# Gates applied to expert rows in their slot, and the last sum of a layer by identity matmuls

### What does this kernel compute?

```python
x = _layernorm(x + attention(x))          # GLA, 4 heads, chunks of 64
x = _layernorm(x + _moe(x, router_w, w_in, b_in, w_out, b_out))

def _moe(x2, ...):
    probs = softmax(x2 @ router_w); top_p, top_e = top_k(probs, 2)
    # (token, expert) pairs sorted by expert: se, sp (gate), st (token)
    h = gelu(xd @ w_in[e] + b_in[e])      # for the rows of expert e
    y = h @ w_out[e] + b_out[e]
    y = y * sp[:, None]
    out = zeros.at[st].add(y)             # every token gets two rows
```

### What was edited?

- `gates` builds for each token a row of 8 values, the gate of each expert or zero. ACT's queue stores it (32 bytes a token) behind the token's row in xrow, which grows from 2048 to 2080 bytes. A slot's gather brings it along, and DVE picks the slot's expert with a one-hot row (`OH`, built in `token_rows`) before it evicts the transposed rows.
- The output bias is added in PSUM. ACT then copies PC and PD to the bf16 row buffer, scaled by the gate; the store, and the next slot's output matmuls, wait for that copy.
- At the end PE forms x + y0 + y1 with six matmuls by the identity in one of three PSUM pairs; the two for x are queued one tile ahead. DVE takes mean and variance from PSUM with bn_stats and bn_aggr, and both halves are normalised from PSUM.

```diff
@@ -78,7 +81,7 @@
     wout_h = din("wout", [NE * 128, 8192])
     wit = nc.dram_tensor("wit", [NE * 128, WROW], BF16, kind="Internal").ap()
     wot = nc.dram_tensor("wot", [NE * 128, WROW], BF16, kind="Internal").ap()
-    xrow = nc.dram_tensor("xrow", [2048, 1024], BF16, kind="Internal").ap()
+    xrow = nc.dram_tensor("xrow", [2048, XROWF], F32, kind="Internal").ap()
     yrow = nc.dram_tensor("yrow", [NS * 128, 1024], BF16, kind="Internal").ap()
     out_h = nc.dram_tensor("out", [2048, 1024], F32, kind="ExternalOutput").ap()
 
@@ -236,6 +240,8 @@
         def x_chunk(n, c):
             return xpt[:, n * 1024 + c * 128:n * 1024 + c * 128 + 128]
 
+        CP = [[PA[:, 0:512], PA[:, 512:1024]], [PB[:, 0:512], PB[:, 512:1024]], [PC[:, :], PD[:, :]]]
+
         def win_of(j, col, width):
             base = ORDER[j] * LANE + col
             return BIG[:, base:base + width]
@@ -270,13 +276,13 @@
             preload(e, 1, WROW, wot)
             preload(e, 2, 0, wit)
             e.wait_ge(s["v_xp"], NT - 1)
-            e.dma_start(out=xrow[cs(NT - 2), :], in_=xpt[:, cs(NT - 2, 1024)]).then_inc(s["d_xr"], 16)
+            e.dma_start(out=xrow[cs(NT - 2), 0:512], in_=xpt[:, cs(NT - 2, 1024)].bitcast(F32)).then_inc(s["d_xr"], 16)
             e.wait_ge(s["v_xp"], NT)
-            e.dma_start(out=xrow[cs(NT - 1), :], in_=xpt[:, cs(NT - 1, 1024)]).then_inc(s["d_xr"], 16)
+            e.dma_start(out=xrow[cs(NT - 1), 0:512], in_=xpt[:, cs(NT - 1, 1024)].bitcast(F32)).then_inc(s["d_xr"], 16)
             e.wait_ge(s["p_wo"], 2 * NT)
             preload(e, 2, WROW, wot)
             for j in range(NS):
-                e.wait_ge(s["v_y"], j + 1)
+                e.wait_ge(s["a_y"], j + 1)
                 e.dma_start(out=yrow[cs(CHUNK[j]), :], in_=YB[j % 2]).then_inc(YSS[j % 2], 16)
             for t in range(NT):
                 e.wait_ge(s["v_cx"], t + 1)
@@ -367,11 +373,13 @@
 
             def gather_x(j):
                 e.indirect_dma_start(
-                    out=XG[j % 10], out_offset=None, in_=xrow,
+                    out=XG[j % 10].bitcast(F32), out_offset=None, in_=xrow,
                     in_offset=bass.IndirectOffsetOnAxis(ap=TK[:, CHUNK[j]:CHUNK[j] + 1], axis=0)).then_inc(XGS[j % 10], 16)
 
             e.wait_ge(s["v_disp"], 1)
             e.wait_ge(s["d_xr"], 16 * NT)
+            for i in range(8):
+                e.wait_ge(s[f"d_g8{i}"], 32)
             e.wait_ge(s["v_xp"], NT)
             e.wait_ge(s["p_wo"], 2 * NT)
             for j in range(4):
@@ -399,7 +408,7 @@
             e.wait_ge(s["v_yp"], 1)
             for t in range(NT):
                 if t >= 4:
-                    e.wait_ge(s["v_cr"], t - 3)
+                    e.wait_ge(s["p_c"], t - 3)
                 for k in range(2):
                     e.indirect_dma_start(
                         out=YG[k][t % 4], out_offset=None, in_=yrow,
@@ -750,13 +759,39 @@
                 e.wait_ge(s[f"d_wo{ORDER[j]}"], 16 * (STEP[j] + 1))
                 e.wait_ge(s["a_ht"], j + 1)
                 if j > 0:
-                    e.wait_ge(s["v_y"], j)
+                    e.wait_ge(s["a_y"], j)
                 for c in range(8):
                     hc = HT[:, cs(c)]
                     e.matmul(PC[:, :], hc, wout_of(j, c * 1024, 512), start=(c == 0), stop=(c == 7))
                     i = e.matmul(PD[:, :], hc, wout_of(j, c * 1024 + 512, 512),
                                  start=(c == 0), stop=(c == 7))
                 i.then_inc(s["p_y"], 1)
+
+            def add_x(t):
+                if t < 2:
+                    e.wait_ge(s["v_hb"], NS)
+                elif t == 2:
+                    e.wait_ge(s["a_y"], NS)
+                else:
+                    e.wait_ge(s["v_cx"], t - 2)
+                    e.wait_ge(s["a_cx"], t - 2)
+                for half in range(2):
+                    e.matmul(CP[t % 3][half], idbf[:, :], xpt[:, t * 1024 + half * 512:t * 1024 + half * 512 + 512],
+                             start=True, stop=False)
+
+            def add_y(t):
+                for k in range(2):
+                    e.wait_ge(s[f"d_yg{k}{t % 4}"], 16 * (t // 4 + 1))
+                    for half in range(2):
+                        i = e.matmul(CP[t % 3][half], idbf[:, :], YG[k][t % 4][:, cs(half, 512)],
+                                     start=False, stop=(k == 1))
+                i.then_inc(s["p_c"], 1)
+
+            add_x(0)
+            for t in range(NT):
+                add_y(t)
+                if t + 1 < NT:
+                    add_x(t + 1)
 
         def act_engine(e):
             def softplus(n):
@@ -868,6 +903,11 @@
                 e.wait_ge(s["v_mx"], r + 1)
                 e.activation(ex8[:, :], mx8[:, :], AF.Exp, bias=nmx[:, 0:1],
                              accum_out=sm[:, 0:1]).then_inc(s["a_ex"], 1)
+
+            def gate_row(t):
+                e.wait_ge(s["v_g8"], t + 1)
+                e.dma_start(out=xrow[cs(t), 512:XROWF],
+                            in_=G8[:, cs(t % 8, 8)]).then_inc(s[f"d_g8{t % 8}"], 16)
 
             for n in range(NPRE):
                 q_out(n, 0)
@@ -917,10 +957,23 @@
                     silu(n, 3)
                 if t > 0:
                     gate_exp(t - 1)
+                if t > 1:
+                    gate_row(t - 2)
             sumsq(NT - 1)
             rstd(NT - 1)
+            gate_row(NT - 2)
             lg_out(NT - 1)
             gate_exp(NT - 1)
+            gate_row(NT - 1)
+            def y_out(j):
+                e.wait_ge(s["v_gsl"], j + 1)
+                e.wait_ge(s["v_y"], j + 1)
+                if j >= 2:
+                    e.wait_ge(YSS[j % 2], 16 * (j // 2))
+                g = gsl[:, j % 4:j % 4 + 1]
+                e.activation(YB[j % 2][:, 0:512], PC[:, :], AF.Copy, scale=g)
+                e.activation(YB[j % 2][:, 512:1024], PD[:, :], AF.Copy, scale=g).then_inc(s["a_y"], 1)
+
             for j in range(NS):
                 e.wait_ge(s["v_hb"], j + 1)
                 if j >= 2:
@@ -930,29 +983,23 @@
                 if j > 0:
                     e.wait_ge(s["p_y"], j)
                 e.activation(HT, T0[:, :], AF.Copy).then_inc(s["a_ht"], 1)
-            def square_sum(t):
-                st = cst4[t % 3]
-                e.wait_ge(s["v_cr"], t + 1)
-                e.drain()
-                e.activation(S[:, 0:1024], CR[t % 3], AF.Square, accum_out=st[:, 1:2])
-                e.activation(st[:, 2:3], st[:, 0:1], AF.Square, scale=1.0 / 1024).then_inc(s["a_csq"], 1)
-
-            square_sum(0)
+                if j > 0:
+                    y_out(j - 1)
+            y_out(NS - 1)
+
             for t in range(NT):
                 st = cst4[t % 3]
                 e.wait_ge(s["v_cvar"], t + 1)
-                e.activation(st[:, 5:6], st[:, 4:5], AF.Ln, bias=epsv[:, 0:1])
-                e.drain()
-                e.activation(st[:, 6:7], st[:, 5:6], AF.Exp, scale=-0.5).then_inc(s["a_crs"], 1)
-                e.drain()
-                e.activation(st[:, 7:8], st[:, 3:4], AF.Copy, scale=st[:, 6:7])
+                e.activation(st[:, 15:16], st[:, 13:14], AF.Ln, bias=epsv[:, 0:1])
+                e.drain()
+                e.activation(st[:, 16:17], st[:, 15:16], AF.Exp, scale=-0.5).then_inc(s["a_crs"], 1)
+                e.drain()
+                e.activation(st[:, 17:18], st[:, 14:15], AF.Copy, scale=st[:, 16:17])
                 if t >= 3:
                     e.wait_ge(OOUT[t % 3], 16 * (t // 3))
                 e.drain()
-                e.activation(CO[t % 3][:, 0:512], CR[t % 3][:, 0:512], AF.Identity,
-                             bias=st[:, 7:8], scale=st[:, 6:7]).then_inc(s["a_cx"], 1)
-                if t + 1 < NT:
-                    square_sum(t + 1)
+                e.activation(CO[t % 3][:, 0:512], CP[t % 3][0], AF.Identity,
+                             bias=st[:, 17:18], scale=st[:, 16:17]).then_inc(s["a_cx"], 1)
 
         def dve_engine(e):
             def softplus(n):
@@ -1099,8 +1146,14 @@
                 e.wait_ge(s["a_ex"], r + 1)
                 e.reciprocal(sm[:, 1:2], sm[:, 0:1])
                 e.drain()
-                e.tensor_scalar(gate[:, 2 * r:2 * r + 2], ex8[:, 0:2], sm[:, 1:2], None,
-                                ALU.mult, ALU.bypass)
+                e.tensor_scalar(gate[:, 0:2], ex8[:, 0:2], sm[:, 1:2], None, ALU.mult, ALU.bypass)
+                if r >= 8:
+                    e.wait_ge(s[f"d_g8{r % 8}"], 16)
+                e.drain()
+                e.tensor_scalar(G8[:, cs(r % 8, 8)], Mk[:, 0:8], gate[:, 0:1], None, ALU.mult, ALU.bypass)
+                e.drain()
+                e.scalar_tensor_tensor(G8[:, cs(r % 8, 8)], Mk[:, 8:16], gate[:, 1:2], G8[:, cs(r % 8, 8)],
+                                       ALU.mult, ALU.add).then_inc(s["v_g8"], 1)
 
             def rank(r):
                 e.wait_ge(s["p_pre"], r + 1)
@@ -1295,6 +1351,10 @@
 
             def evict_xt(j):
                 e.wait_ge(s["p_mxt"], j + 1)
+                if j >= 4:
```

(73 more changed lines are left out.)

### Where does the old version spend its time?

How to read it: one execution, slowest core, us unless ns; L and a number is a source line. 1 busy time by engine, 2 the same in 40 slices (tenths; PEclk the granted TensorE clock), 3 DMA queues, 4 the chain that set the end, 5 groups by cost and what they waited for, 6 DMA issues and landing times.

```text
span 1137.5 us, 18632 instructions; the slowest of 8 cores (1117.3 to 1137.5 us)
## 1 busy us (share of the span) xinstructions
PE 945.9 (83%) x5570; PEld 478.3 (42%) x5570; DVE 558.3 (49%) x1386; ACT 436.3 (38%) x865; POOL 267.9 (24%) x316
## 2 busy tenths in 40 slices
PE   4866999999999999999999953878899899999200
PEld 1432444444554454545545521434355455554100
DVE  1222766676556555665566554223233344343486
ACT  1212555555454545455545520212122222222276
POOL 6000221213201110111011114232233334321471
PEclk9996999999999999999999975767799999999755
DMA  9999999999999999980000764263463922642385
GB/s 137 170 190 171 125 135 118 112 128 148 123 132 113 131 138 126 108 109 29 29 28 2 218 236 129 57 238 108 145 230 103 352 63 77 233 143 89 110 289 211
DMA packets 49279, 157.28 MB, mean 138 GB/s; under 512 B 14304, under 2 KB 14560, under 8 KB 46624
## 3 DMA queue, kind: packets, MB, share of 16 engines
q0 software_dynamic: 34640, 110.43, 56.4%
q1 hardware_dynamic: 14544, 45.67, 12.0%
HBM read 342.98 MB, written 60.56 MB: 355 GB/s over the span
## 4 chain that ended last, share of the span: by engine, by line
PE 67%; DMA 7%; DVE 6%; ACT 6%; issue 6%; DVEq 2%; ACTq 2%; POOL 2%; another core or an unknown queue 1%; POOLq 0%; SPq 0%
PE PA L444 25%; PE PA L559 8%; PE PC L756 5%; PE PD L757 5%; DMA BIG<-wit,WORK 5%; PE T L412 3%; PE PA L732 3%; PE PA L734 3%; PE PB L732 3%; PE PB L734 3%; DMA BIG<-wq 2%; DVEq L972 1%; ACT BIG L937 1%; PE T L438 1%; PE PB L412 1%
## 5 line engine op out<-in xcount | busy, mean ns | idle before, releaser
L444 PE MATMUL PA<-BIG,xptm 128*128 128x512 bf16 x1536 | 360.9, 385 | 34.1 <-DMA BIG<-wq 18.5
L444 PEld LDWEIGHTS PA<-BIG,xptm 128*128 128x128 bf16 x1536 | 147.9, 100 | 197.7 <-issue 45.5
L756 PE MATMUL PC<-BIG,WORK 128*128 128x512 bf16 x312 | 123.1, 395 | 1.4 <-ACT WORK L932 1.4
L757 PE MATMUL PD<-BIG,WORK 128*128 128x512 bf16 x312 | 123.1, 395 | 0.0
L559 PE MATMUL PA<-BIG,WORK 128*128 128x512 bf16 x512 | 122.2, 383 | 0.0
L928 ACT ACTIVATE WORK<-WORK 128x1024 bf16<-128x1024 f32 x39 | 41.2, 1057 | 180.0 <-DVE WORK L1307 180.0
L346 POOL TENSOR_SCALAR WORK<-iota_s,pk 128x128 bf16<-128x128 bf16 x32 | 19.3, 603 | 384.8 <-DVE pk L1123 383.9
L363 POOL DMA_INDIRECT BIG<-wot,WORK x39 | 38.6, 990 | 205.5 <-DVE WORK L1322 204.7
L732 PE MATMUL PA<-BIG,WORK 128*128 128x512 bf16 x160 | 65.4, 409 | 10.1 <-DMA BIG<-wit,WORK 10.1
L1321 DVE TENSOR_TENSOR WORK<-PC,BIG 128x512 bf16<-128x512 f32 x39 | 26.9, 691 | 92.0 <-PE PD L757 92.0
L732 PE MATMUL PB<-BIG,WORK 128*128 128x512 bf16 x152 | 63.2, 416 | 9.7 <-DMA BIG<-wit,WORK 9.7
(11 more groups left out here) (214 smaller groups left out, 1583.3 us busy)
## 6 DMA issues: line engine op xcount, KB each, us to landing
wit<-win POOLq DMA_DIRECT2D x8, 2048.0 KB, 120.3
wot<-wout POOLq DMA_DIRECT2D x8, 2048.0 KB, 137.1
yrow<-WORK SPq DMA_DIRECT2D x39, 256.0 KB, 2.0
WORK<-x SPq DMA_DIRECT2D x16, 512.0 KB, 13.2
out<-BIG SPq DMA_DIRECT2D x16, 512.0 KB, 4.3
BIG<-wit SPq DMA_DIRECT2D x3, 2304.0 KB, 16.1
BIG<-wot SPq DMA_DIRECT2D x3, 2304.0 KB, 17.3
xptm<-xt POOLq DMA_DIRECT2D x16, 256.0 KB, 50.5
```

The source lines that it names most:

```text
L444: i = e.matmul(dst, x_chunk(n, c), W[:, base + cs(c, 512).start:base + cs(c, 512).stop], start=(c == 0), stop=(c == 7))
L756: e.matmul(PC[:, :], hc, wout_of(j, c * 1024, 512), start=(c == 0), stop=(c == 7))
L757: i = e.matmul(PD[:, :], hc, wout_of(j, c * 1024 + 512, 512), start=(c == 0), stop=(c == 7))
```

### What were the times without the change?

| what | value |
|---|---|
| time, median of 3 runs | 1128.82 us (1127.79 to 1131.05) |
| the profiled execution's own time | 1139.03 us |
| its span, slowest core (5) | 1137.5 us (cores 1117.3 to 1137.5) |
| busy: PE, DVE, ACT, POOL | 945.9 us (83%), 558.3 (49%), 436.3 (38%), 267.9 (24%) |
| mean granted TensorE clock, core 5 | 0.911 |
| software DMA queue / hardware DMA queue | 110.43 MB / 45.67 MB |

### Faster or slower?

Run time went down by 0.65%.

The changed kernel takes 1124.0 us (median of 18 runs, 1121.36 to 1138.98) beside 1132.17 us for the kernel before in the same runs: a ratio of 0.9935, 95% interval [0.9917, 0.9954]. It is 0.65% faster.

A forecast was written before the change was run, and what follows sets the result against it. The prediction took the end as bound by compute and transfers almost together, then by transfers. Its terms, -7.5 + 1.3 + 1.5 + 0.7 = -4 us and perhaps 1 us more from a shorter chain, gave 1124 us, range 1115 to 1132.

The forecast's parts named there:

- The end's pace falls from 3.66 us to about 3.2 and saves 7.5 us: End, Ln to Ln per token tile: from 3.66 us to 3.2, perhaps 3.1; fifteen intervals save 15 x 0.5 = 7.5 us.
- The kernel before is paced there by compute and transfers almost together: End before the change: 3.66 us a tile, DMA engines 0.90 busy at 296 GB/s, compute and transfers both near the limit.
- The new pace is that of the transfers, 1.05 MB at 329 GB/s: End after the change: 512 KB gathered and 512 KB stored a tile at 296/0.90 = 329 GB/s take 3.2 us.
- PE's clock is 0.50, and six matmuls take 2.6 us: End, per tile: at clock 0.50 a 512-column matmul takes 0.43 us, so six identity matmuls take 2.6 us.
- DVE's own work is 2.6 us a tile: End, per tile: three DVE passes over half a row at 0.69 us and about 0.5 us of small ones, 2.6 us.
- Two scaled copies by ACT behind the last slot, 1.3 us: Behind the last expert slot: ACT's two scaled copies before the last store add about 1.3 us to the path.
- In earlier slots the copies hide: Earlier expert slots: ACT's copies cost nothing, as ACT idled 1.45 us and 3.5 us of input matmuls precede the next output matmuls.
- Gate work in attention leaves 1 to 2 us: Attention: about 0.5 us of gate work, some 0.1 us perhaps left over in each of 14 tiles, 1 to 2 us.
- 0.7 us between the stages: Between the stages: the one-hot table and the last gate row add about 0.7 us.
- 3.5 us given back: Costs set against the saving: 1.3 us behind the last slot, 1.5 in attention, 0.7 between the stages.

### Why was the prediction right, and where its reasons were not?

The prediction was 1124 us, range 1115 to 1132; measured were 1124.0 us, with the kernel before at 1132.17 in the same runs. The main cause of the outcome is that the end's sums left DVE and ACT: with the sums put back on DVE, and all the rest of the change kept, the kernel took 1133.18 us, 1.0013 of the kernel before, and a tile 3.65 us. With the identity matmuls a tile takes 3.27 us in the mean of eight cores instead of 3.71. How much of that is due to the matmuls and how much to bn_stats in place of the square was not separated.

That the number was met to the microsecond is luck. The prediction took 4 to 5 us off the 1128.82 us of three earlier runs; in the runs beside the changed kernel the kernel before took 1132.17, and the gain was 8.2 us. The direction and the place of the gain were forecast, its size was forecast too small.

- **The end's pace falls from 3.66 us to about 3.2 and saves 7.5 us: right in size.** From first to last Ln the mean went from 55.7 to 49.0 us, 6.7 us less, and the first Ln comes 1.4 us sooner after the first gather (9.7 us instead of 11.0).
- **The kernel before is paced there by compute and transfers almost together: wrong.** With half of each output row left out, the kernel before kept its 3.71 us a tile on all eight cores and took 1130.75 us, 0.9978 of its full time. It was paced by DVE (8.8 of 10 us busy) and ACT, which hand each tile to and fro. The DMA share of 0.90 was misread: on core 0 it was 0.88 at 239 GB/s in that run, and 0.88 at 282 GB/s with full stores.
- **The new pace is that of the transfers, 1.05 MB at 329 GB/s: the step that failed, though its number came out.** 3.2 us is no uniform pace but a mean of two unlike things, on top of the 2.6 us in which DVE handles a tile when nothing is waited for. The first are waits for transfers, which the prediction had in mind. On cores 0 to 3 of the changed kernel a gather takes 7.2 to 8.2 us to land (median of each core) and a tile 3.05 to 3.16 us. With half of the output row stored, cores 4 to 7 had 5.2 to 6.1 us to land and 2.7 us a tile, and with a sixteenth 3.8 to 3.9 us to land and 2.6 us a tile. The second is one long interval from one tile to the next, of 7 to 9 us in these runs, on the four cores of one die of the chip (cores 0 to 3, or 4 to 7), which fewer bytes do not remove: with half stores cores 0 to 3 kept an end of 67 to 69 us and the kernel took 1125.43 us, with a sixteenth they kept 66.7 to 69.1 us and the kernel took 1126.69 us. In it DVE waits for PE's signal and not for rows: with a sixteenth stored, PE had the sums of a tile ready on core 0 at 1066.9 us, and DVE started on them at 1072.30. In the profiled execution of the changed kernel it is on cores 4 to 7, and core 7, the slowest, has 10.6 us of it. Nor is 329 GB/s a ceiling: core 0 of the changed kernel moved 348 GB/s over 10 us, and with six output buffers core 4 reached 364, although its mean over the 15 intervals was 333. The Trainium skill, page "DMA: Bandwidth & Descriptors", section "Specifications", puts the share of one core in the HBM at about 358 GB/s. The windows of 10 us lie near it, and one window of 5 us in the run with eight tiles of gathered rows showed 392; so over short stretches the measurement goes above it.
- **PE's clock is 0.50, and six matmuls take 2.6 us: in part too dear, without effect.** With matmuls in the end the granted clock was 1.00 and 0.66 in two windows of 10 us on core 0. PE was not the limit (5.3 to 6.8 of 10 us busy).
- **DVE's own work is 2.6 us a tile: right.** Two statistics of 0.69 us, 0.21 and 0.15 of small ones and 0.81 for the normalised half, with gaps 2.6 us.
- **Two scaled copies by ACT behind the last slot, 1.3 us: right.** From the last output matmul to the first gather of the end 4.80 us became 6.15; the copies took 0.69 + 0.59 us.
- **In earlier slots the copies hide: right.** The output matmuls waited for ACT 2.5 us in all 39 slots together, after 1.4 before, and the slots' stage shows no loss: its mean was 346.9 to 348.9 us in six traces with the copies, 346.8 and 350.0 in two without.
- **Gate work in attention leaves 1 to 2 us: it left nothing.** Attention ended at 678.3 us after 678.4. In the tile looked at, the 0.5 us on DVE used up a 0.33 us pause and part of the next.
- **0.7 us between the stages: right.** 20.2 us became 20.8.

So the forecast of 7.5 us saved and 3.5 us given back stands against 8.1 us saved (6.7 + 1.4) and 2.3 us given back (1.35 + 0.6 + 0.3 behind the last Ln) in the mean of the cores. Another 1.2 us of the mean span is in the stages that the change hardly touches and comes from one core, whose slots took 362.9 us in the one profiled execution of the kernel before.

What makes the long interval is open. It stays without stores, and more gathers in flight go with a longer one: with room for eight tiles instead of four, the end grew from 67 to 69 us to 77 to 80 us on four cores and the kernel to 1135.82 us, 1.0014 of the kernel before, while the spans of the other four stayed below those of the changed kernel (1111.1 us after 1115.2, the median of each core over its executions, averaged over the four). On 19 of the 20 cores with such an interval DVE's longest idle time is not due to late rows: PE had begun the last matmul of the tile at least 4.2 us before DVE started on it. The Trainium skill, page "DMA: Bandwidth & Descriptors", section "Why a DMA increments its semaphore by 16 and not by 1", says that a transfer is split over up to 16 DMA engines that finish independently, and counts as landed only with the last of them. One engine that lags could hold back PE by that rule, but in the 12.26 us in which DVE stood still on core 0, PE had already read and summed the rows of the tile. The cores concerned are those of one die each time (0 to 3 in four runs, 4 to 7 in the changed kernel), and their traces alone have lost part of the records of PE's signal. Whether the signal came late by itself or because it was being recorded was not tested.

### What carries over to other kernels?

A high busy share of the DMA engines does not tell that transfers bind. Take bytes away in the kernel before: if the pace stays, as 3.71 us did here, the engines own it, and work moved to an idle engine pays. Once they no longer own it, judge the waits core by core and by the longest single one, for the time is that of the slowest core. For such a wait, look at what the producer had done when it ended: here PE's sums lay ready for 5 to 10 us while DVE stood still, and neither fewer bytes nor a deeper ring of gathers helped.

### What did the runs show of the hardware that was not expected?

- DMA share and bytes do not scale with each other: 0.88 busy at 239 GB/s and 0.88 busy at 282 GB/s in the same stretch of core 0 in two runs, which differ in the length of the stored rows; in the mean of 16 windows 0.78 at 219 GB/s and 0.86 at 273.
- On core 7 of the changed kernel DVE and POOL both resumed at 1082 us on a signal of PE whose last matmul for that tile began at 1072.5 us. In the run with eight tiles of gathered rows the same distance reached 17.9 us; for the first tile it is 0.7 us on every core.
- Twice the room for gathered rows made the end about 10 us longer on four cores (77.3 to 79.7 us after 67.3 to 69.2 on the same cores of the changed kernel), and the time with it. On the other four the end was 69 to 71 us.
- The same program had an end of 58.3 to 59.5 us on four cores and of 66.7 to 69.1 us on the other four, with a sixteenth of the output stored.
- In the end of the changed kernel PE was granted the full clock (1.00, that is 2.4 GHz) from 1080 to 1090 us on core 0 and 0.66 behind it, where the PE of the kernel before, with no work in the end, had 0.50 (1.2 GHz) from 1053 us on.
